# Queries turned one a step beside the keys, and one copy for both

**Profiler page.** How to read it: one execution, slowest core, us unless ns; L and a number is a source line. 1 busy time by engine, 2 the same in 40 slices (tenths; PEclk the granted TensorE clock), 3 DMA queues, 4 the chain that set the end, 5 groups by cost and what they waited for, 6 DMA issues and landing times. The chain is left out here.

```text
span 167.8 us, 5972 instructions
## 1 busy us (share of the span) xinstructions
PE 145.2 (87%) x1871; PEld 85.2 (51%) x1871; DVE 136.8 (82%) x581; ACT 129.7 (77%) x216; POOL 126.8 (76%) x368
## 2 busy tenths in 40 slices
PE   1968889979999999999999999999999999984651
PEld 1964645536555555555555555555555555452230
DVE  2437645887998999999989998898899999989881
ACT  1158987997898889888988898889888888854320
POOL 6074899786897989798979897987677777667520
PEclk9999999999999999999999999999999999999555
DMA  1899993011001120112011211111112100000010
GB/s 29 260 326 333 295 350 110 12 29 22 7 8 23 25 76 11 21 27 69 19 24 25 51 35 27 25 47 35 27 27 77 51 16 19 16 19 16 18 31 22
DMA packets 16784, 11.16 MB, mean 67 GB/s; under 512 B 1776, under 2 KB 16112, under 8 KB 16752
## 3 DMA queue, kind: packets, MB, share of 16 engines
q1 hardware_dynamic: 15264, 9.97, 22.2%
q10 hardware_dynamic: 1488, 0.80, 1.7%
HBM read 7.09 MB, written 2.10 MB: 55 GB/s over the span
## 5 line engine op out<-in xcount | busy, mean ns | idle before, releaser
L631 ACT ACTIVATE probs<-scores,bias_all 128x2048 f32<-128x2048 f32 x32 | 63.0, 1970 | 13.6 <-issue 12.8
L789 PE MATMUL scores<-qT,kT 32*128 32x512 f32 x256 | 36.5, 639 | 0.1
L806 PE MATMUL outs<-probs,v_ones 128*32 128x128 f32 x1024 | 34.6, 276 | 1.1 <-issue 0.6
L806 PEld LDWEIGHTS outs<-probs,v_ones 128*32 128x32 f32 x1024 | 26.1, 109 | 11.1 <-issue 11.1
L518 POOL TENSOR_SCALAR hr<-h,h_fac 128x512 f32<-128x512 f32 x32 | 22.0, 687 | 3.8 <-issue 3.8
L1062 DVE SCALAR_TENSOR_TENSOR h<-ups,prod_s,silu_g 128x512 f32<-128x512 f32 x32 | 23.9, 746 | 0.0
L657 ACT ACTIVATE tanh_g<-gates,gate_s 128x512 f32<-128x512 f32 x32 | 22.8, 712 | 1.1 <-PE gates L836 1.0
L665 ACT ACTIVATE hqT<-turned 128x512 f16<-128x512 f16 x32 | 19.7, 616 | 4.5 <-PE turned L863 4.5
L1052 DVE SCALAR_TENSOR_TENSOR silu_g<-tanh_g,gates 128x512 f32<-128x512 f32 x32 | 21.7, 678 | 0.6 <-ACT tanh_g L657 0.6
L1068 DVE TENSOR_REDUCE h_peak<-h 128x1 f32<-128x512 f32 x32 | 21.5, 673 | 0.1
L873 PEld LDWEIGHTS turned<-w_downT,hqT 128*128 128x128 f16 x128 | 7.6, 101 | 23.9 <-issue 19.8
(11 more groups left out here) (95 smaller groups left out, 292.9 us busy)
## 6 DMA issues: line engine op xcount, KB each, us to landing
ctx_all<-in_ctx SPq DMA_DIRECT2D x1, 2048.0 KB, 14.3
result<-x_all SPq DMA_DIRECT2D x32, 64.0 KB, 1.6
qT<-q_rows SPq DMA_DIRECT2D x96, 16.0 KB
ctx_all<-in_ctx SPq DMA_DIRECT2D x1, 1024.0 KB, 12.1
ctx_all<-in_ctx SPq DMA_DIRECT2D x2, 256.0 KB, 7.6
ctx_all<-in_ctx SPq DMA_DIRECT2D x1, 512.0 KB, 10.2
x_all<-in_x SPq DMA_DIRECT2D x1, 512.0 KB, 10.2
x_all<-in_x SPq DMA_DIRECT2D x2, 128.0 KB, 6.0
```

The lines of the kernel that those rows point to most:

```text
L631: act.activation(probs[:, p, :, :].rearrange("p h q -> p (h q)"), scores[:, :], ACT.Exp, bias=bias_all[:, t.at(k)], scale=SCALE).then_inc( ...
L789: last = pe.matmul(scores[:, 512 * g:512 * (g + 1)], kT[rows, p, :], qT[rows, t.side(k, 8), :], start=True, stop=True)
L806: last = pe.matmul(sums_ps[32 * c:32 * (c + 1), 128 * r:128 * (r + 1)], pair[:, 32 * i:32 * (i + 1)], probs[:, p, 2 * (4 * r + c) + i, :], ...
```

**Starting point.**

| | before |
|---|---|
| median of 3 runs | 169.73 us |
| the profiled execution | 169.71 us, span 167.8 us |
| TensorE matmuls busy | 145.2 us (87%) |
| VectorE busy | 136.8 us (82%) |
| ScalarE busy | 129.7 us (77%) |
| GpSimd busy | 126.8 us (76%) |
| ACT L631, the exponential, 128x2048 | x32, 63.0 us, mean 1970 ns, 13.6 us idle before |
| PE L789, the scores | x256, 36.5 us |
| qT<-q_rows, DMAs | x96, 16.0 KB each |
| sums_sb<-outs, copy of 256 columns | 0.39 us in the middle of the trace |

**Task.**

```python
def attention(memory, query, b, seq_len):        # query is _layernorm(x)
    k_mem, v_mem = jnp.split(memory, 2, axis=2)
    Q = _split_heads(query, NUM_HEADS) * dh ** (-0.5)
    Kh, Vh = _split_heads(k_mem, NUM_HEADS), _split_heads(v_mem, NUM_HEADS)
    logits = jnp.einsum('bhqd,bhkd->bhqk', Q, Kh) + b
    valid = (jnp.arange(S)[None, :] < seq_len[:, 0:1]).astype(jnp.float32)
    logits = logits + MASK_VALUE * (1.0 - valid)[:, None, None, :]
    return merge_heads(jnp.einsum('bhqk,bhkd->bhqd', jax.nn.softmax(logits, axis=-1), Vh))

x = x + attention(ctx, _layernorm(x), b, seq_len)
y = _layernorm(x)
x = x + _bitlinear(_silu(_bitlinear(y, w_gate)) * _bitlinear(y, w_up), w_down)
```

**Modification.** The block `four_turn` and the copy `four_out` go away. `k_turn` for the keys of batch b now also turns the queries of batch b + 6, for those from the ninth batch on, into the 128 columns beside the keys; `k_out` copies both in one activation of 256 columns to one of eight sides of `k_q`, which takes the place of `kT` and `q_rows`. `place_four` waits for the `k_out` with the last of its four queries and reads them from `k_q`. Waits are changed to fit.

```diff
@@ -15,6 +15,7 @@
 GROUPS = 4
 PLACES = HEADS // GROUPS
 FIRST_BATCHES = 8
+AHEAD = 6
 MASK_VALUE = -1.0e12
 LN_EPS = 1e-5
 QUANT_EPS = 1e-5
@@ -176,9 +177,8 @@
 
         q_apart = sb("q_apart", [128, 2, PLACES * APART])
         q_n = sb("q_n", [128, 8, D])
-        q_rows = sb("q_rows", [128, 2, 4 * 128])
         qT = sb("qT", [128, 8, PLACES * 128])
-        kT = sb("kT", [128, 2, 128])
+        k_q = sb("k_q", [128, 8, 2 * 128])
         probs = sb("probs", [128, 2, HEADS, 128])
         v_ones = sb("v_ones", [128, 2, HEADS // 2, 2, 32 + VW])
         sums_sb = sb("sums_sb", [128, 2, 2, 128])
@@ -234,7 +234,7 @@
         tokens_ps = outs[:, 256:512]
         xq_ps = gates[:, 0:128]
         k_ps = ups[:, 0:128]
-        four_ps = ups
+        q_beside_ps = ups[:, 128:256]
         tokens = tokens_ps.rearrange("p (a c) -> p a c", c=32)[:, :, 0:2 * VW].rearrange("p a (i c) -> p a i c", c=VW)
 
         FIRST = [0, 2, 4, 8, 16, 32]
@@ -256,7 +256,7 @@
         stats1_done, mean1_done, neg1_done, vare1_done, rstd1_done = sem("stats1_done"), sem("mean1_done"), sem("neg1_done"), sem("vare1_done"), sem("rstd1_done")
         q_done, q_turned, qT_done = sem("q_done"), sem("q_turned"), sem("qT_done")
         neg1_set, vare1_set, rstd1_set, q_set = sem("neg1_set"), sem("vare1_set"), sem("rstd1_set"), sem("q_set")
-        four_turned, rows_out, placed = sem("four_turned"), sem("rows_out"), [sem("placed_even"), sem("placed_odd")]
+        placed = [sem("placed_even"), sem("placed_odd")]
         k_turned, kT_done, v_set = sem("k_turned"), sem("kT_done"), sem("v_set")
         scored, weighed = sem("scored"), sem("weighed")
         summed, sums_out, sums_turned = sem("summed"), sem("sums_out"), sem("sums_turned")
@@ -342,13 +342,13 @@
 
             def place_four(t, n):
 
-                sp.wait_ge(rows_out, n - 1)
+                sp.wait_ge(kT_done, 4 * n + 4 - AHEAD)
                 sp.wait_ge(scored, 4 * n - 4)
                 for head in range(HEADS):
                     rows = slice(HD * head, HD * (head + 1))
                     sides, j = slice(4 * (n % 2), 4 * (n % 2) + 4), head % PLACES
                     sp.dma_start(qT[rows, sides, 128 * j:128 * (j + 1)],
-                                 q_rows[rows, n % 2, :].rearrange("p (b q) -> p b q", b=4)).then_inc(placed[n % 2], 16)
+                                 k_q[rows, sides, 128:256]).then_inc(placed[n % 2], 16)
 
             def step(t):
                 t.run(store, -16)
@@ -430,8 +430,8 @@
                 b = t.value(k)
                 pool.wait_ge(rstd1_set, t.count(k) - FIRST_BATCHES)
                 pool.wait_ge(neg1_set, t.count(k) - FIRST_BATCHES)
-                if b // 4 >= 4:
-                    pool.wait_ge(four_turned, b // 4 - 3)
+                if t.has(k - 8) and b >= 2 * FIRST_BATCHES:
+                    pool.wait_ge(k_turned, b - 8 - AHEAD + 1)
                 pool.tensor_scalar(q_n[:, t.side(k, 8), :], row(x_all, t, k), neg1[:, b:b + 1], rstd1[:, b:b + 1],
                                    ALU.add, ALU.mult).then_inc(q_set, 1)
 
@@ -603,23 +603,19 @@
 
             def k_out(t, k):
 
-                p = t.side(k)
+                n = (t.value(k) - 8 + AHEAD) // 4
                 act.wait_ge(k_turned, t.count(k))
-                if t.has(k - 2):
-                    act.wait_ge(scored, t.count(k - 2))
-                act.activation(kT[:, p, :], k_ps, ACT.Copy).then_inc(kT_done, 1)
+                if t.has(k - 8):
+                    act.wait_ge(scored, t.count(k - 8))
+                    if t.value(k) - 8 + AHEAD >= FIRST_BATCHES:
+                        act.wait_ge(placed[n % 2], DMAS_OF_FOUR * (n // 2))
+                width = 256 if FIRST_BATCHES <= t.value(k) + AHEAD < B else 128
+                act.activation(k_q[:, t.side(k + AHEAD, 8), 0:width], ups[:, 0:width], ACT.Copy).then_inc(kT_done, 1)
 
             def q_out(t, k):
 
                 act.wait_ge(q_turned, t.count(k))
                 act.activation(qT[:, t.value(k), :], q_ps[:, :], ACT.Copy).then_inc(qT_done, 1)
-
-            def four_out(t, n):
-
-                act.wait_ge(four_turned, n - 1)
-                if n >= 4:
-                    act.wait_ge(placed[n % 2], DMAS_OF_FOUR * (n // 2 - 1))
-                act.activation(q_rows[:, n % 2, :], four_ps[:, :], ACT.Copy).then_inc(rows_out, 1)
 
             def weigh(t, k):
 
@@ -673,7 +669,6 @@
                 t.run(tanh_of, -11)
                 t.once(w_out_gate, 9)
                 t.once(w_sum_gate, 0)
-                t.run_four(four_out, 0)
                 t.once(w_sum_down, 7)
                 t.run_first(q_out, -6)
                 t.once(w_out_up, 9)
@@ -755,14 +750,6 @@
                     last = pe.transpose(q_ps[:, 128 * j:128 * (j + 1)], q_apart[:, p, 128 * j:128 * (j + 1)], ident_f[:, :])
                 last.then_inc(q_turned, 1)
 
-            def four_turn(t, n):
-
-                pe.wait_ge(kT_done, 4 * n - 3)
-                pe.wait_ge(q_set, 4 * n - 4)
-                for i in range(4):
-                    last = pe.transpose(four_ps[:, 128 * i:128 * (i + 1)], q_n[:, 4 * (n % 2) + i, :], ident_f[:, :])
-                last.then_inc(four_turned, 1)
-
             def k_turn(t, k):
 
                 if t.has(k - 5):
@@ -772,11 +759,15 @@
                 elif t.has(k - 1):
                     pe.wait_ge(kT_done, t.count(k - 1))
                 arrived(pe, ctx_in, t, k)
-                pe.transpose(k_ps, row(ctx_all, t, k)[:, 0:D], ident_f[:, :]).then_inc(k_turned, 1)
+                last = pe.transpose(k_ps, row(ctx_all, t, k)[:, 0:D], ident_f[:, :])
+                if FIRST_BATCHES <= t.value(k) + AHEAD < B:
+                    pe.wait_ge(q_set, t.count(k) + AHEAD - FIRST_BATCHES)
+                    last = pe.transpose(q_beside_ps, q_n[:, t.side(k + AHEAD, 8), :], ident_f[:, :])
+                last.then_inc(k_turned, 1)
 
             def score(t, k):
 
-                p, n = t.side(k), t.value(k) // 4
+                n = t.value(k) // 4
                 if t.has(k - 1):
                     pe.wait_ge(weighed, t.count(k - 1))
                 pe.wait_ge(kT_done, t.count(k))
@@ -786,7 +777,7 @@
                     pe.wait_ge(placed[n % 2], DMAS_OF_FOUR * (n // 2))
                 for g in range(GROUPS):
                     rows = slice(ROWS * g, ROWS * (g + 1))
-                    last = pe.matmul(scores[:, 512 * g:512 * (g + 1)], kT[rows, p, :], qT[rows, t.side(k, 8), :], start=True, stop=True)
+                    last = pe.matmul(scores[:, 512 * g:512 * (g + 1)], k_q[rows, t.side(k + AHEAD, 8), 0:128], qT[rows, t.side(k, 8), :], start=True, stop=True)
                 last.then_inc(scored, 1)
 
             def sum_keys(t, k):
@@ -838,9 +829,7 @@
             def project_up(t, k):
 
                 p = t.side(k)
-                if t.has(k + 11) and t.side(k, 4) == 0:
-                    pe.wait_ge(rows_out, t.value(k) // 4 + 1)
-                elif t.has(k + 4):
+                if t.has(k + 4):
                     pe.wait_ge(kT_done, t.count(k + 4))
                 elif t.has(k - 1):
                     pe.wait_ge(h_done, t.count(k - 1))
@@ -885,7 +874,6 @@
                 t.once(w_turn_down, 8)
                 t.run(project_gate, -11)
                 t.run(sums_turn, -9)
-                t.run_four(four_turn, 0)
                 t.once(w_turn_up, 9)
                 t.run(score, -7)
                 t.run(down, -13)
```

**Forecast.** The prediction took a ring of scores, exponential, copy of sums and TensorE's ordered work, 4.09 us a step, as the bound. From 169.7 us it took 2.6 us for spread transposes and added 2.5 us of placement waits: 169.6 us, range 167.2 to 172.6.

**After the run.** Slower: a run takes 2.0% more time than it did.

The kernel after takes 173.3 us (median of 6 runs, 171.95 to 174.2), beside 169.7 us of the kernel before (6 runs, 169.27 to 171.1): a ratio of 1.020, with a 95% interval of 1.0172 to 1.0229. It is slower. The profiled execution took 173.47 us, with a span of 171.7 us beside 167.8 us.

The account below looks back on a forecast made before the run.

Parts of the forecast that it names:

- The ring and the gain: Scores, exponential, copy of sums, TensorE in order: 4.09 us a step; spreading six blocks of transposes gains 6 x 0.43 = 2.6 us.
- The wider copy: Copy to SBUF of 256 instead of 128 columns: 0.39 against 0.29 us, hidden by ScalarE's idle 0.45 us before each exponential.
- The late start: Placement waits for the next step's copy, starting 0.16 us ahead of that step's scores; first scores needing it come 12.43 us later.
- The size of the waits: Scores waiting for the placement: three waits of 0.7 us and two of 0.2 us, 2.5 us in all.
- The landing: After the sixteen issues: about 0.9 us until traffic ends, read from the first four; 13.0 us in all, 13.1 with semaphores.
- The scatter of the issues: Sixteen placement issues on SP's queue: taken as 12.11 us, or 11.63 us for the last two fours.
- the forecast of no change: Whole kernel: 169.7 - 2.6 + 2.5 = 169.6 us, gain given back as placement waits; chance 0.52 of within 1%.
- The prediction's way to slower: Each of five placement waits becomes 1.5 us, giving 174.6 us; chance 0.26 of slower by over 1%.
- A landing that is seen later than the traffic shows: One of two reasons, at the end of the placement's DMAs, for five waits of 1.5 us each and 174.6 us.
- The strided source: The other reason, in what the placement's DMAs read, for five waits of 1.5 us each and 174.6 us.

**Why the prediction was wrong.**

The main cause of the slowdown: the placement of each four queries starts one step later, and its sixteen DMAs no longer land in time. In the profile, TensorE waits five times, 5.9 us in all, for them ahead of the scores, and these scores stand in the ring that sets the time: the scores, their exponential, the copy of the sums and TensorE's work up to the next scores. With the whole work kept and the placement started one step (4.09 us) earlier, the kernel took 167.5 us instead of 173.3 us. With only eight of the sixteen DMAs, the queries of heads 8 to 15 left out, it took 167.4 us. With the late start put alone into the kernel before it took 172.6 us, beside 169.6 us.

**The ring and the gain, right.** The prediction said that the four transposes ahead of the scores cost 0.43 us in each of six steps, and that they are free once one stands beside each key transpose, so that 167.1 us would be left if the placement landed in time. Measured with no waits: 167.4 us with half of the DMAs and 167.5 us with the earlier start, a gain of 2.1 to 2.2 us instead of 2.6 us. An ordinary step takes 4.08 us after the change, with the second transpose in it. The small rest lies mostly in the first steps: between the fifth and the sixth scores TensorE's key transpose now waits 0.35 us for VectorE's product, and that interval takes 4.32 us instead of 4.09 us, the next one 5.56 us instead of 5.46 us.

**The wider copy, right.** It was put at 0.10 us in ScalarE's idle time. It takes 0.40 us instead of 0.29 us, and the idle time before the exponential falls from 0.45 to 0.34 us, with no change of the step.

**The late start, right in its mechanism.** The prediction said that the scores come 12.4 us after the placement may start, that the first set of four batches doesn't wait, and that the waits of the other five are new. Just these five stand in the profile.

**The size of the waits, the step that failed.** The prediction put them at 0.7 us where the issues take 12.11 us and at 0.2 us where they take 11.63 us, 2.5 us in all. Measured, the five steps are longer by 1.66, 0.76, 1.28, 0.74 and 1.77 us, 6.2 us in all. Two terms of the sum above all were too small:

- The landing, from the end of the last issue to the scores. The prediction put it at 0.9 us up to the end of the traffic and 0.1 us for the semaphores, 1.0 us. Measured, each of the five scores starts 1.51 to 1.53 us behind the end of the last issue. The difference of 0.5 us in each makes 2.6 us. About 0.1 us of it is a wrong end of the issues. In the first set of four batches of the kernel before, from which the landing was taken, the last issue starts at 41.13 us and ends at 41.82 us, not at 42.1 us:

```profile
41.13 0.69 SPq L350 DMA_DIRECT2D qT<-q_rows  x1
```

  The other 0.4 us is the time from the last packet to the waiting engine, which is about 0.5 us and was put at 0.1 us. In the second of the waiting steps the packets end at about 81.4 us and the scores start at 81.87 us. The Trainium skill, page "DMA: Bandwidth & Descriptors", section "Anatomy of one DMA — SWDGE (gpsimd) path", says for DMAs of GpSimd's queue that a fixed cost of about 2.0 us is mostly the wait for the receipt of the last write, without which the semaphore can't be raised. These DMAs are issued by SP, from SBUF to SBUF, and the trace divides their time otherwise: of 2.2 us from the start of the last issue to the scores, about 1.3 us lie ahead of the first packet, 0.4 us are the packets, and only 0.5 us lie behind them. The measurement decides here.

- The scatter of the issues. The prediction took the lengths of the trace before, at most 12.11 us for sixteen. Now and then one issue takes 1 to 1.7 us in place of 0.69 us. In the kernel before this falls into slack, or among the stores. After, every such delay in one of the last five sets goes straight into the scores. In the last set of sixteen the last issue took 1.71 us:

```profile
131.50 1.71 SPq L350 DMA_DIRECT2D qT<-k_q  x1
```

  The three longer sets of issues took 12.5, 12.1 and 12.7 us, together 1.0 us more than assumed. That could also be why the runs of the kernel after spread over 171.95 to 174.2 us at granted clocks of 0.957 to 0.965, while both kernels without waits and with the transposes spread stay within 0.4 us. It isn't shown, as only one execution was profiled.

These two make 3.6 us, and the placement starts 0.12 instead of 0.16 us ahead of a step's scores, 0.2 us in all. With them the 2.5 us become about 6.2 us.

So the forecast of no change came from a balance of two terms of 2.6 and 2.5 us, of which the second was 6.2 us. The prediction's way to slower gave each wait 1.5 us, near the 1.24 us of the mean, for one of two reasons. A landing that is seen later than the traffic shows is what was found, though smaller. The strided source is out: with the late start alone, from the old buffer, the issues take the same 11.63 us and the scores come the same 1.53 us behind them.

**What the late start hides.** With the late start alone and the four transposes kept ahead of the scores the kernel took 172.6 us, about as long as with the whole change. Once the placement sets the step, its transposes are done inside the wait, so moving them gains nothing there. Of the six blocks of four transposes only the first two stand ahead of scores that don't wait for the placement, and there the step still takes 4.52 us.

**What to carry to other kernels.**

When a change moves the start of a chain of DMAs, take from the trace how long it is until the engine that waits is let go: last issue to first use, 2.2 us here, and not the end of the traffic. Sixteen DMAs of 16 KB from one queue took 11.63 us or more to issue, 0.73 us each, so the lead in steps has to cover the issues, the landing and one or two slow issues. If a spread of work over steps gives up one step of lead, win it back first: here one step earlier turned 173.3 us into 167.5 us.

**What was not expected of the hardware.**

- A DMA of 16 KB from SBUF to SBUF takes SP 0.69 us to issue, 0.73 us from one to the next, but most stores of 64 KB only 0.34 to 0.44 us. So the issue isn't a matter of bytes alone.
- Single issues of a placement take up to 1.71 us and of a store up to 2.22 us (in the kernel with the earlier start), mostly at places that change from run to run; no run here shows what holds them up.
- The scores are let go about 0.5 us after the last packets of the placement (about 81.4 to 81.87 us), and the first packet of a DMA comes about 1.3 us after the start of its issue (43.82 to 45.15 us).
